# Exponentials of a key group in two activations, over two PSUM banks and over one

**Profile.** The page is one execution under the profiler, slowest core; times in us unless marked ns, Lnnn a source line. Parts: engine busy times, 40 slices in busy tenths (PEclk is TensorE's granted clock), DMA queues, the critical chain, the costliest instruction groups (busy, mean ns, idle before and its releaser), DMA issues. The chain is left out here.

```text
span 1405.0 us, 25653 instructions
## 1 busy us (share of the span) xinstructions
PE 1244.3 (89%) x8288; PEld 816.3 (58%) x8288; DVE 1025.2 (73%) x1964; ACT 717.9 (51%) x1058; POOL 535.5 (38%) x685
## 2 busy tenths in 40 slices
PE   5999999997676899999999999988659999999997
PEld 4887877886653666666666666654223444444442
DVE  4566575674555888888888888887457888888884
ACT  3524224232325666666566566654426666666664
POOL 6443332510435776677666666773300000000000
PEclk9999999998768999999999999998879999999998
DMA  7657665524466666677766666664144555555553
GB/s 242 238 106 250 131 214 144 154 101 148 95 190 109 119 130 133 128 138 137 137 119 120 126 128 128 128 119 79 49 133 117 130 130 133 146 124 131 134 131 83
DMA packets 202858, 190.83 MB, mean 136 GB/s; under 512 B 114140, under 2 KB 148060, under 8 KB 201110
## 3 DMA queue, kind: packets, MB, share of 16 engines
q1 hardware_dynamic: 192282, 161.96, 49.2%
q0 software_dynamic: 7680, 25.17, 7.5%
q10 hardware_dynamic: 2832, 2.89, 1.0%
HBM read 121.00 MB, written 47.19 MB: 120 GB/s over the span
## 5 line engine op out<-in xcount | busy, mean ns | idle before, releaser
L743 ACT ACTIVATE stage<-a_ps 128x1536 f32<-128x1536 f32 x128 | 186.2, 1455 | 59.2 <-PE a_ps L920 59.2
L655 POOL TENSOR_SCALAR_AFFINE_SELECT stage<-stage 128x512 f32<-128x512 f32 x256 | 158.5, 643 | 64.1 <-ACT stage L743 59.3
L1026 DVE TENSOR_REDUCE a_mx<-a_ps 128x4 f32<-128x1024 f32 x128 | 155.5, 1215 | 3.7 <-PE a_ps L902 3.6
L1327 PE MATMUL f_psA<-wgq,f_xq 128*128 128x512 bf16 x512 | 133.7, 384 | 24.6 <-DMA f_xq<-f_xb 12.6
L1023 DVE TENSOR_REDUCE a_mx<-a_ps 128x4 f32<-128x512 f32 x128 | 88.1, 688 | 66.7 <-PE a_ps L896 66.5
L1306 ACT ACTIVATE f_th<-f_psA,f_sc 128x512 f32<-128x512 f32 x128 | 87.1, 680 | 93.2 <-PE f_psA L1327 93.0
L1327 PE MATMUL f_psA<-wuq,f_xq 128*128 128x512 bf16 x512 | 133.1, 383 | 0.0
L1383 DVE SCALAR_TENSOR_TENSOR f_hh<-f_th,f_psA 128x512 f32<-128x512 f32 x128 | 87.5, 683 | 54.6 <-ACT f_th L1306 52.7
L1339 PE MATMUL f_psD<-f_wdq,f_hq 128*128 128x512 bf16 x512 | 118.8, 386 | 6.4 <-DMA f_hq<-f_hs 6.2
L918 PE MATMUL a_ps<-a_Q,a_K 99*128 99x512 bf16 x256 | 81.4, 401 | 42.1 <-ACT stage L743 38.7
L256 PE MATMUL e_psY<-e_whi,e_xhi 128*128 128x512 f32 x384 | 106.8, 400 | 10.0 <-DVE e_xlo L369 10.0
(11 more groups left out here) (154 smaller groups left out, 2677.5 us busy)
## 6 DMA issues: line engine op xcount, KB each, us to landing
a_Q<-pq_scratch SPq DMA_DIRECT2D x192, 128.0 KB
e_raw<-in_w_ffn SPq DMA_DIRECT2D x12, 1024.0 KB, 8.1
pq_scratch<-a_parts SPq DMA_DIRECT2D x32, 384.0 KB, 2.6
h_scratch<-e_h SPq DMA_DIRECT2D x32, 256.0 KB, 2.2
hb<-h_scratch SPq DMA_DIRECT2D x16, 512.0 KB, 4.1
stage<-h_scratch SPq DMA_DIRECT2D x16, 512.0 KB, 5.2
h_scratch<-stage SPq DMA_DIRECT2D x16, 512.0 KB, 4.8
f_hb<-h_scratch SPq DMA_DIRECT2D x32, 256.0 KB, 2.8
```

The source lines that it names most:

```text
L655: pool.affine_select(out=v, in_=v, compare_op=ALU.is_ge, fill=0.0, base=0, pattern=[[0, REP], [1, P]], channel_multiplier=-1).then_inc(cau ...
L743: act.activation(PR[:, g % 3, :], bank(TB, 3), ACT.Exp, scale=HD ** -0.5).then_inc(exp_set, 1)
L1026: dve.reduce_max(mx[:, 1, REP * g:REP * (g + 1)], bank(SB + 1, 2).rearrange("p (h k) -> p h k", h=REP), axis=AX.X)\
L1327: m = pe.matmul(psA[:, b + n % 2, :], xq[:, u, k, :], w[:, k, n * D:(n + 1) * D], start=(k == 0), stop=(k == KD - 1))
```

**Timings so far.**

- time, median of 3 runs: 1402.95 us (1402.25 to 1408.72)
- profiled execution, its own time: 1406.71 us
- its span: 1405.0 us
- busy in the span: PE 89%, DVE 73%, ACT 51%, POOL 38%
- busy in 600 to 700 us (attention), of 100 us: PE 93.5, DVE 87.2, POOL 68.5, ACT 59.5
- L743 exponential, 128x1536, x128: 1455 ns each, 186.2 us in all
- L655 causal selection, 128x512, x256: 643 ns each, 158.5 us in all
- idle of TensorE before L918 (x256): 42.1 us, of it 38.7 us ended by L743
- L717 activation out of two PSUM banks, 128x1024: 1.02 us
- L729 activation out of one PSUM bank, 128x512: 0.58 to 0.60 us

**Task.**

```python
q = (x @ wq.T).reshape(bs, seq_len, N_HEADS, HEAD_DIM).transpose(0, 2, 1, 3)
k = (x @ wk.T).reshape(bs, seq_len, N_KV_HEADS, HEAD_DIM).transpose(0, 2, 1, 3)
v = (x @ wv.T).reshape(bs, seq_len, N_KV_HEADS, HEAD_DIM).transpose(0, 2, 1, 3)
q = _apply_rope(q, cos, sin)
k = _apply_rope(k, cos, sin)
...
attn = jnp.einsum('bhqd,bhkd->bhqk', q, k) * SCALE
attn = jnp.where(causal, -jnp.inf, attn)
attn = jax.nn.softmax(attn, axis=-1)
out = jnp.einsum('bhqk,bhkd->bhqd', attn, v)
...
return out @ wo.T
```

**Change tried.** The exponential of a key group becomes two activations: over the first two banks (128x1024) and over the third (128x512). Each counts in `exp_set`, and `scores_t` counts in `t_ps` after the second and after the third bank, so that all counts of both semaphores double. The first two banks of the next group wait for the first exponential alone, the third for the second. Each of the two causal selections waits for its own exponential.

```diff
                     if has(i, 0, B - 1):
                         if has(i, 1, B):
-                            sp.wait_ge(t_ps, G * i - G // 2 * (1 - b))
+                            sp.wait_ge(t_ps, 2 * G * i - G * (1 - b))
                             sp.sem_inc(held, 1)
...
             def causal(i, g):
 
-                pool.wait_ge(exp_set, G * i + g + 1)
-                pool.sem_inc(held, 1)
                 lo = PR[:, g % 3, 0:4 * S].rearrange("p (h q) -> p h q", h=REP)[:, :, 0:P]
                 up = PR[:, g % 3, 4 * S:].rearrange("p (h q) -> p h q", h=REP)
-                for v in (lo, up):
+                for b, v in enumerate((lo, up)):
+                    pool.wait_ge(exp_set, 2 * (G * i + g) + b + 1)
+                    pool.sem_inc(held, 1)
                     pool.affine_select(out=v, in_=v, compare_op=ALU.is_ge, fill=0.0, base=0,
                                        pattern=[[0, REP], [1, P]], channel_multiplier=-1).then_inc(causal_set, 1)
...
             def exps(i, g):
-                act.wait_ge(t_ps, G * i + g + 1)
-
                 act.wait_ge(pv_ps, G * i + (-1, 0, -2)[g] + 3 if g < 3 else G * i + g - 2 + 3)
-                act.activation(PR[:, g % 3, :], bank(TB, 3), ACT.Exp, scale=HD ** -0.5).then_inc(exp_set, 1)
+                for b, (first, n) in enumerate(((0, 2), (2, 1))):
+                    act.wait_ge(t_ps, 2 * (G * i + g) + b + 1)
+                    act.activation(PR[:, g % 3, first * 2 * S:(first + n) * 2 * S], bank(TB + first, n), ACT.Exp,
+                                   scale=HD ** -0.5).then_inc(exp_set, 1)
...
                 else:
-                    pe.wait_ge(exp_set, G * i + g)
+                    pe.wait_ge(exp_set, 2 * (G * i + g) - 1)
                 R = KROWS + MROWS
                 for b in range(2):
-                    pe.matmul(bank(TB + b), K[0:R, c, g, 0:P], Q[0:R, c, REP * g + 2 * b:REP * g + 2 * b + 2, :],
-                              start=True, stop=True)
+                    m = pe.matmul(bank(TB + b), K[0:R, c, g, 0:P], Q[0:R, c, REP * g + 2 * b:REP * g + 2 * b + 2, :],
+                                  start=True, stop=True)
+                m.then_inc(t_ps, 1)
+                if g > 0:
+                    pe.wait_ge(exp_set, 2 * (G * i + g))
                 pe.matmul(bank(TB + 2), K[0:R, c, g, P:S], Q[0:R, c, REP * g:REP * (g + 1), P:S],
                           start=True, stop=True).then_inc(t_ps, 1)
...
                     if soft:
-                        pe.wait_ge(exp_set, G * i)
+                        pe.wait_ge(exp_set, 2 * G * i)
                     turn_x(i + 2)
```

**Effect.** The edit saved 1.6% of the run time.

The changed kernel takes 1381.61 us (median, 1380.48 to 1382.62) against 1403.77 us for the kernel before, measured beside it: ratio 0.984, 95% interval 0.981 to 0.986, so 22 us faster. The forecast was 1395 us, with a range down to 1386 us.

A forecast was written before the change was run, and what follows sets the result against it. It took the ScalarE-TensorE loop to set the pace where neither has enough other work; -5.6 us (14 images), -1.1 us (last scores) and -3 us (last softmax), together about -9 us, gave 1395 us, between 1386 and 1406 us.

The forecast's parts named there:

- The loop: ScalarE exponential and TensorE refill in key groups: the split cuts 2.36 us to about 1.71 us, until other limits rule.
- last softmax: Groups of the last softmax, alternating 1.71 and 2.12 us after the split: eight times -0.4 us, -3 us.
- The cost of the second instruction: Groups where ScalarE is never idle: two activations add about 0.05 us, up to 0.2 us if their overlap is lost.
- The floor that TensorE was said to set: Groups with scores interleaved: L918 starts 0.57 us after L902, which needs 0.43 us; TensorE gives back 0.14 us a group.
- ScalarE's full groups: Groups with three or four activations, taking 2.56 us with ScalarE never idle: three an image at +0.07 us.
- The later end of the last exponential: Last exponential in each of 14 images ends later, costing 0.1 us.
- GpSimd's share: GpSimd, with one more semaphore wait a group, may, like VectorE, take part of the gain of about 9 us.
- the last scores: The last scores, which have no rotation work beside them: -1.1 us.

**Why the prediction had the direction and the mechanism, and less than half of the gain.**

**The main cause.** Before, the exponential over three PSUM banks and the matrix products that refill them took turns: 1.45 us of exponential, 0.06 us, 0.85 us of refill, 2.36 us in all. The split lets TensorE refill two banks while the second exponential reads the third. With this early refill alone, the kernel's time was 0.988 (0.985 to 0.990) of the time before, and a sequence took 36.30 instead of 36.93 us; with the whole change it was 0.984 and 35.80 us. Put the refill alone back behind both exponentials, and the ratio is 0.990 with 36.33 us. With the split made but every wait as before, the ratio is 1.005, with 37.18 us and a round of 2.42 us: the gain comes from the waits and not from the shorter instructions. So either part shortens the loop (to 1.99 us with the early refill alone, 2.21 us with the early start and the early selections), and together they give less than their sum: 1.38 us a sequence below the 37.18 us, against 0.88 us for the early refill alone and 0.85 us for the early start together with the early selections.

**The loop: right.** The forecast was 1.71 us from pair to pair with the whole change, and 2.12 us where ScalarE has other work. Measured in the last softmax were 1.78 and 1.81 us, and 2.11 us (L919 is the refill, which was L918 before):

```profile
976.15 1.51 ACT L743 ACTIVATE stage<-a_ps 128x1024 f32<-128x1024 f32 x2 [0.27 <-PE a_ps L919]
...
977.23 0.60 PE L919 MATMUL a_ps<-a_Q,a_K 99*128 99x512 bf16 x2
...
977.55 0.48 ACT L757 ACTIVATE a_un<-a_ps,a_pick 128x256 f32<-128x256 f32 x1
977.91 0.49 ACT L758 ACTIVATE a_den<-a_ps,a_pick 128x256 f32<-128x256 f32 x1
978.26 1.53 ACT L743 ACTIVATE stage<-a_ps 128x1024 f32<-128x1024 f32 x2
```

From 976.15 to 978.26 us, ScalarE sets the pace. The 0.1 us over the 1.71 us lies mostly between the refill and the next pair, which took 0.71 us and not 0.63 us; the step ahead of these three took 2.24 us. The stretch from first to last group gave 3.3 us; 3 us were forecast, as eight times 0.4 us. That the sums agree so well is partly luck: there are seven steps, and the last four, with TensorE's granted clock at 0.96 before and 0.95 after, gave 1.5 us. The first three gave 1.8 us, in a stretch at 0.50 before and 0.58 after that the forecast did not reckon with.

**The cost of the second instruction: right.** 0.05 us a group was forecast, 1.51 us for the pair against 1.45 us was measured. With the split made but every wait left as before, a sequence was 0.25 us longer and the kernel 6.5 us slower (ratio 1.005). The Trainium skill, ScalarE: Activation LUTs, section What ACT_TABLE_LOAD costs, gives 186 ns + 0.833 ns an element for an activation with immediate scale and bias, and an overlap of about 93 ns for two in a row. By these figures the estimate for the pair is 1.04 + 0.61 - 0.09 = 1.56 us. The trace agrees on the overlap (0.10 us) and has 1.02 and 0.59 us for the two, 1.51 us for the pair, and that decides.

**The floor that TensorE was said to set: wrong, the step that failed.** The prediction took what TensorE could give back from a single place: a group with scores and products with values, where the refill follows the scores after 0.57 us of which 0.43 us are needed, so 0.14 us a group, and it booked -0.15 us for four or five groups of a sequence, -0.4 us a sequence in all. Measured were -1.13 us. The size was right where TensorE is full: 2.36 less 0.14 us is 2.22 us, and after the change the refills of such groups follow each other at that distance.

```profile
728.70 0.60 PE L919 MATMUL a_ps<-a_Q,a_K 99*128 99x512 bf16 x2
...
730.92 0.60 PE L919 MATMUL a_ps<-a_Q,a_K 99*128 99x512 bf16 x2
...
733.14 0.60 PE L919 MATMUL a_ps<-a_Q,a_K 99*128 99x512 bf16 x2
```

What failed is that it was taken for all groups that ScalarE does not fill. The code says why: the products with the values run two groups behind (`if g > 1`), so the first two groups have none, and TensorE is far from full there. The timeline of the kernel before has it in the open:

```profile
733.54 0.60 PE L918 MATMUL a_ps<-a_Q,a_K 99*128 99x512 bf16 x2 [0.96 <-ACT stage L743]
...
735.99 0.61 PE L918 MATMUL a_ps<-a_Q,a_K 99*128 99x512 bf16 x2 [0.96 <-ACT stage L743]
```

After the change, the same groups of another sequence:

```profile
722.80 1.51 ACT L743 ACTIVATE stage<-a_ps 128x1024 f32<-128x1024 f32 x2
...
723.88 0.60 PE L919 MATMUL a_ps<-a_Q,a_K 99*128 99x512 bf16 x2 [0.24 <-ACT stage L743]
...
724.20 0.63 ACT L737 ACTIVATE a_parts<-a_rot 128x512 bf16<-128x512 f32 x1
...
724.72 1.51 ACT L743 ACTIVATE stage<-a_ps 128x1024 f32<-128x1024 f32 x2
...
726.49 0.63 ACT L737 ACTIVATE a_parts<-a_rot 128x512 bf16<-128x512 f32 x1 [0.26 <-DVE a_rot L1023]
...
728.25 0.61 PE L903 MATMUL a_ps<-a_K,a_Q 125*128 125x256 bf16 x4 [0.43 <-DVE a_mx L1030]
```

From the first to the second exponential 1.92 us instead of 2.44 us: -0.52 us in one step, until ScalarE is full (no idle time between 722.80 and 726.23). The next step gains nothing, as VectorE now comes last: ScalarE waits 0.26 us for its rotation, TensorE 0.43 us for its maxima. VectorE's addition for the rotation takes 1.14 us there, begun behind an instruction of GpSimd; where the first exponential was held back until all three banks are full, it began ahead of GpSimd's, took 0.68 us, and this step came down to 2.01 us. From the seventh to the eighth group 2.38 became 2.09 us, less than the 2.22 us taken for TensorE's floor: the groups ahead are held by ScalarE at 2.61 and 2.40 us, TensorE works off its part in the slack, and ScalarE is not idle in this step either. All in all the four steps that ScalarE's work did not fill before gave 0.93 us, where four or five times 0.15 us was booked.

**Left out of the sum: the first exponential of a sequence.** It starts when two banks are full instead of three, 0.45 instead of 0.75 us after the start of the activation ahead of it, -0.30 us a sequence. This gain is there, but it isn't worth its size: with the first exponential held until all three banks are full, a sequence took the same 35.80 us, as the groups behind it then ran 0.32 us faster. Where the selections on GpSimd came late too, holding it back cost 0.23 us (36.30 against 36.07 us). In the sum, the step into the next sequence was booked at +0.1 us and measured -0.33 us, over half of the 0.76 us that the sum missed in each sequence (0.37 us with its terms added up exactly, against 1.13 us).

**ScalarE's full groups: right.** +0.07 us was forecast for three groups, +0.05, +0.05 and +0.03 us were measured. The later end of the last exponential, booked at +0.1 us, did not show: the step from the last exponential to the next sequence is 0.33 us shorter as a whole (19.54 against 19.87 us).

**GpSimd's share: named as a risk, and it was a gain.** The prediction feared one more wait a group. But the first selection now starts after the first exponential. With both selections held until after the second one, the last group's products waited 0.42 us for GpSimd, and a sequence took 36.07 instead of 35.80 us.

**Not in the forecast: TensorE's clock.** In three of the twelve inner sequences of the kernel before, the granted clock fell to its lower level for some microseconds after the idle stretches of the first groups (mean 0.75 in 772 to 774 us, 0.50 in 774 to 776 us), and each such sequence took 38.3 instead of 36.9 us. In the kernel after, all stay at 1.00 and 35.8 us. Three times 1.4 us is 4.2 of the 24.2 us between the two traces. In the inner sequences such falls were absent from all five kernels whose loop was shortened (the whole change and four with part of it), and from the kernel before with TensorE's idle time filled; they were there with the split alone (three sequences of 38.5 us). One trace of each kernel was taken. The Trainium skill, TensorE: Matmul & The Clock Gate, section Part 1: The HAM clock gate, says that a clock gate follows how busy TensorE has been of late, and has half rate as its idle state; the traces agree on the level (0.50) and on the order, the fall behind idle stretches of 0.96 us. What the clock is worth in the time isn't settled: filling the idle time removed the falls from the trace and raised the mean granted clock in each of ten executions (0.956 to 0.963, against 0.947 to 0.955 without), but the timed ratio was 0.999 (0.997 to 1.001). That excludes that the clock is most of the gain.

**The account.** Forecast: 0.4 us for each of 14 sequences, 1.1 us for the last scores and 3 us for the last softmax, 9.7 us; the time named was 8 us below the time before. Measured between the traces: 12 x 1.1 = 13 us in inner sequences, 4.2 us from the clock, 2.7 us in the two sequences behind them, 3.3 us in the last softmax, 1.0 us elsewhere.

**What to carry to other kernels.**

Where two engines take turns on one PSUM buffer, write down the loop (work, handover, work, handover) and look for the groups in which it alone sets the pace; release part of the buffer early and start on part of it early, and test the two apart: here each gave over half of the gain by itself (0.63 us a sequence for the early refill alone, 0.60 us for the rest without it, of 1.13 us). A floor of another engine must be read in every group of the pipeline, the first and last ones above all, where part of the work is missing; one group's slack times the number of groups is no estimate. The idle time ahead of the waiting instruction, listed by group of the sequence, shows where the slack is (0.96, 0.96, then 0 to 0.2 us), though not how much comes back: the first of the two steps gained 0.52 us, the second nothing, as another engine came last.

**What was not expected of the hardware.**

The granted clock fell in three of twelve equal sequences, and in none of the traces with a period 0.6 us or more shorter: equal idle stretches did not always cost the same. Back-to-back activations overlapped also across a semaphore wait that was already met, the two exponentials by 0.10 us (1.02 + 0.59 us took 1.51 us), so the second instruction cost 0.06 us and not the 0.16 us that an activation has besides its elements (1.45 us for 1536 and 1.02 us for 1024 elements make 0.43 us for 512, and leave 0.16 of the 0.59 us). The same addition on VectorE took 0.68 us begun 0.07 us ahead of an instruction of GpSimd, and 1.14 us begun 0.14 us behind it; the two orders stand in two kernels that differ only in when the first exponential may start.
